# Head weights behind the first strip, the choice of extra rows ahead of the first kept block, late loads issued by GpSimd

**Profile.** The page is one execution under the profiler, slowest core; times in us unless marked ns, Lnnn a source line. Parts: engine busy times, 40 slices in busy tenths (PEclk is TensorE's granted clock), DMA queues, the critical chain, the costliest instruction groups (busy, mean ns, idle before and its releaser), DMA issues.

```text
span 261.1 us, 3007 instructions; the slowest of 8 cores (252.6 to 261.1 us)
## 1 busy us (share of the span) xinstructions
PE 214.5 (82%) x1001; PEld 175.5 (67%) x1001; DVE 170.9 (65%) x389; ACT 127.1 (49%) x231; POOL 25.3 (10%) x50
## 2 busy tenths in 40 slices
PE   0299899799999999969994698999985959996930
PEld 0199687588677788758883676888864849775720
DVE  1330799955689794795508599935699874477580
ACT  1534894777765555426216340626774114822620
POOL 8000231010121000003000000030000220000010
PEclk9999999999999999979999689999997986999595
DMA  4999399999999447747994961599857800010011
GB/s 136 282 301 334 114 310 295 339 333 309 342 312 218 118 117 126 209 139 100 205 324 110 212 209 48 122 336 245 239 147 134 246 34 0 30 50 13 0 41 53
DMA packets 19239, 47.22 MB, mean 181 GB/s; under 512 B 2176, under 2 KB 5264, under 8 KB 16784
## 3 DMA queue, kind: packets, MB, share of 16 engines
q1 hardware_dynamic: 17280, 41.44, 56.3%
q0 software_dynamic: 448, 2.62, 3.5%
q10 hardware_dynamic: 1488, 2.88, 3.4%
HBM read 46.41 MB, written 0.53 MB: 180 GB/s over the span
## 4 chain that ended last, share of the span: by engine, by line
DVE 36%; DMA 33%; PE 11%; ACT 9%; issue 6%; SPq 2%; POOL 1%; POOLq 0%; DVEq 0%; ACTq 0%
DMA t_part<-adj_t 22%; DMA a_ring<-adj 8%; DMA w_early<-w_seq 4%; DVE t_part L993 4%; DVE a_part L997 3%; PE acc L1397 3%; ACT a_part L693 3%; DVE z_lo L893 2%; ACT junk L654 2%; ACT a_part L691 2%; DVE late L862 2%; DVE v_lo L883 2%; DVE kept L864 2%; PE acc L1559 2%; DVE top_val L897 2%
## 5 line engine op out<-in xcount | busy, mean ns | idle before, releaser
L691 ACT ACTIVATE a_part<-a_part,exps 128x512 f32<-128x512 f32 (+3 forms) x40 | 26.1, 652 | 64.3 <-DVE a_part L997 63.9
L1366 PE MATMUL acc<-v_hi,late 128*128 128x512 f32 x128 | 52.4, 409 | 4.5 <-DVE v_lo L883 3.5
L1380 PE MATMUL acc<-v_hi,kept 128*128 128x512 f32 x128 | 52.7, 411 | 0.0
L1380 PE MATMUL acc<-v_lo,kept 128*128 128x512 f32 x128 | 51.8, 405 | 0.0
L1366 PE MATMUL acc<-v_lo,late 128*128 128x512 f32 x128 | 51.4, 402 | 0.0
L993 DVE SCALAR_TENSOR_TENSOR t_part<-a_part,t_part 128x512 f32<-128x512 f32 (+3 forms) x40 | 24.3, 607 | 30.8 <-DMA t_part<-adj_t 30.7
L1366 PEld LDWEIGHTS acc<-v_hi,late 128*128 128x128 f32 x128 | 25.0, 195 | 12.6 <-issue 6.4
L654 ACT ACTIVATE junk<-a_ring 128x2048 bf16<-128x2048 f32 x14 | 26.7, 1908 | 12.6 <-DMA a_ring<-adj 12.6
L1380 PEld LDWEIGHTS acc<-v_hi,kept 128*128 128x128 f32 x128 | 25.3, 198 | 5.3
L1380 PEld LDWEIGHTS acc<-v_lo,kept 128*128 128x128 f32 x128 | 25.2, 197 | 5.3
L1366 PEld LDWEIGHTS acc<-v_lo,late 128*128 128x128 f32 x128 | 25.0, 196 | 5.1
(11 more groups left out here) (252 smaller groups left out, 318.0 us busy)
## 6 DMA issues: line engine op xcount, KB each, us to landing
a_ring<-adj SPq DMA_DIRECT2D x14, 1024.0 KB, 9.5
a_part<-adj SPq DMA_DIRECT2D x28, 256.0 KB, 6.4
t_part<-adj_t SPq DMA_DIRECT2D x28, 256.0 KB, 6.3
x_tile<-x SPq DMA_DIRECT2D x16, 256.0 KB, 9.2
own_rows<-adj SPq DMA_DIRECT2D x2, 1024.0 KB, 9.4
w_early<-w_seq SPq DMA_DIRECT2D x1, 1024.0 KB, 9.4
rs_row<-rs_flat SPq DMA_DIRECT2D x1, 1024.0 KB, 13.6
w_raw<-w_seq ACTq DMA_DIRECT2D x1, 1024.0 KB, 8.7
```

The costliest lines, as they stand in the source:

```text
L691: nc.scalar.activation(t, t, ACT.Square, scale=2.0, bias=exps[:, 2:3]).then_inc(squared, 1)
L1366: mm = nc.tensor.matmul(acc[:, j, :], late_cols(k)[:, j, :], v[:, k, :], start=(k == 0 and n == 0), stop=(k == NB - 1 and n == 1))
L1380: mm = nc.tensor.matmul(acc[:, bank, :], kept[:, j, k, :], v[:, k, :], start=(k == 0 and i == 0), stop=(k == NB - 1 and i == 1))
```

**Timings so far.**

| | us |
|---|---|
| median of 3 runs | 263.23 (258.93 to 265.05) |
| profiled execution, its own time | 262.91 |
| span of the slowest core in it (core 7) | 261.1 |
| spans of all cores | 252.6 to 261.1 |
| TensorE matmul busy | 214.5 (82%) |
| VectorE busy | 170.9 (65%) |
| ScalarE busy | 127.1 (49%) |
| GpSimd busy | 25.3 (10%) |

**Computes.**

```python
# x (2048, 512), adj (2048, 2048): symmetric, normalized, with self loops
a   = (adj + adj.T) * 0.5 + I
d   = sum(a, 1) ** -0.5
y   = (adj @ (d[:, None] * a * d[None, :])) @ x      # Coefficient2 is adj
x   = layernorm(x + y)
seq = (x @ W_seq).reshape(N, 16, 32)
s   = leaky_relu(score1(seq, a1)[:, :, None] + score2(seq, a2)[:, None, :], 0.2)
p   = softmax(s + (1 - adj) * -65500.0)
h   = elu((p @ seq) @ W_out + b_out)
out = layernorm(x + h)
```

**Modification.**

- TensorE: the head weights' 16 transposes stay first, but their 32 products (`score_weights`) come after seven of the eight blocks of strip 0; strip 1's first seven blocks and the norm follow, then the eighth block of both.
- ScalarE copies the head weights' result after strip 3 instead of before strip 1, and VectorE squares them at strip 3 instead of 1.
- Strip 0's late marks get a buffer of their own (`late_first`), so marks wait for TensorE from strip 4 on. The loads of the first check pieces wait for strip 0's unit.
- Block 15 of z comes first in order instead of eighth, and z tiles change places.
- `count` comes before the first kept block and `spots` within it; `listing` before it is half through the second. On VectorE the checks are spread anew: none before the first kept block's z (3 before), 9 instead of 11 before the third's, 13 instead of 16 before the fourth's, 32 instead of 30 before the seventh's, 2 instead of 4 between the last two.
- W, W_out, the bias and the own rows of x are loaded by GpSimd instead of ScalarE; W is split into high and low part before check 27 instead of behind the last z.

```diff
--- before.py
+++ after.py
@@ -103,6 +103,7 @@
         a_ring = [at(f"a_ring{i}", (152 + 8 * i) * K, [P, N]) for i in range(3)]
         x_tile = [at(f"x_tile{u}", (128 + 2 * u) * K, [P, D]) for u in range(4)]
         late = [at(f"late{i}", (176 + 4 * i) * K, [P, LATE, P], F32R) for i in range(3)]
+        late_first = at("late_first", 192 * K, [P, LATE, P], F32R)
         a_vec = at("a_vec", 188 * K + 512, [P, 2])
         a_heads = at("a_heads", 188 * K + 544, [P, 2, HC])
         head_mask = at("head_mask", 188 * K + 576, [P, HC])
@@ -111,7 +112,7 @@
         junk = at("junk", 198 * K, [P, N], BF16)
 
 
-        z_place = {8 + n: 152 + 4 * n for n in range(4)} | {12: 176, 13: 180, 14: 128, 15: 184, 7: 132,
+        z_place = {15: 152, 9: 156, 10: 160, 11: 164, 12: 176, 13: 180, 8: 128, 14: 184, 7: 132,
                   6: 112, 5: 116, 4: 96, 3: 100, 2: 80, 1: 84, 0: 88}
         z_hi = {j: at(f"z_hi{j}", z_place[j] * K, [P, D], F32R) for j in range(NB)}
         z_lo = {j: at(f"z_lo{j}", (z_place[j] + 2) * K, [P, D], F32R) for j in range(NB)}
@@ -344,13 +345,13 @@
 
 
         left = {
-            "wosplit_hi": 1, "wosplit_lo": 1, "wo_in": 16, "b_in": 16, "bhi_ready": 1, "b_ready": 2, "y_read": ROWS,
+            "wosplit_hi": 1, "wosplit_lo": 1, "bhi_ready": 1, "b_ready": 2, "y_read": ROWS,
             "ln_step": 2 * ROWS, "var_ready": ROWS, "rstd_ready": ROWS, "x1_ready": ROWS, "x1_kept": OB, "turned": OB + CT,
             "thi": ROWS, "tlo": ROWS, "weigh_step": 10, "shifted": 1, "exp_ready": 1, "weighted": OB + 1, "h_turned": OB,
             "h_hi": OB, "h_lo": OB, "projected": OB, "elu_exp": OB, "tail_step": 4 * OB, "tail_var": OB, "rstd_step": OB,
             "out_ready": 1, "out_shift": 1, "first_ready": 1, "out_done": 0, "probs": 1, "got": 1,
         }
-        shared = {name: sem(f"way_{name}") for name in left}
+        shared = {name: sem(f"way_{name}") for name in (*left, "wo_in", "b_in")}
 
         class Path:
 
@@ -426,6 +427,8 @@
 
         near, full = Path({}), General(left)
 
+        near.wo_in = near.b_in = Signal(wx_in, 32)
+
         def rows_of(k):
             return own_rows[k] if k < OB else a_ring[(k - OB) % 3]
 
@@ -436,7 +439,7 @@
                 eng.wait_ge(ring_in[(k - OB) % 3], 16 * ((k - OB) // 3 + 1))
 
         def late_cols(k):
-            return late[(k + 2) % 3]
+            return late[(k - 1) % 3] if k else late_first
 
         def diag_block(k):
             return kept[:, k, k, :] if k < KEPT else late_cols(k)[:, k - KEPT, :]
@@ -445,8 +448,8 @@
         y_order = [*range(OB, ROWS), *range(OB)]
 
 
-        z_order = [*range(KEPT, NB), *range(KEPT - 1, -1, -1)]
-        z_bank = [*range(LATE)] + [n % 2 for n in range(KEPT)]
+        z_order = [NB - 1, *range(KEPT, NB - 1), *range(KEPT - 1, -1, -1)]
+        z_bank = [LATE - 1, *range(LATE - 1)] + [n % 2 for n in range(KEPT)]
 
         ahead = 34
 
@@ -485,6 +488,8 @@
                 k, lo, hi = chunks[c]
                 sp.dma_start(t_part[c % T_PARTS][:, 0:hi - lo], adj_tb[k][:, lo:hi]).then_inc(turned_in[c % T_PARTS], 16)
 
+
+            sp.wait_ge(unit_done, 1)
             load_part(0)
             load_turned(0)
             load_part(1)
@@ -617,9 +622,18 @@
             pool.wait_ge(block_done, 1)
             fetch(e_rows[0][:], adj, e_get[:, 0:1], e_in[0])
             fetch(e_rows[1][:], adj, e_get[:, 1:2], e_in[1])
+            pool.wait_ge(mixed, 1)
+            nc.gpsimd.dma_start(w_raw[:], w_v).then_inc(wx_in, 16)
             pool.wait_ge(mixed, 2)
+            for b in range(OB):
+                nc.gpsimd.dma_start(x_t[b][:], x_b[b]).then_inc(xo_in, 16)
             for e in range(EB):
                 fetch(x_t[OB + e][:], x, e_get[:, e:e + 1], xe_in)
+
+            pool.wait_ge(block_done, KEPT)
+            pool.wait_ge(wx_in, 16)
+            nc.gpsimd.dma_start(wo_raw[:], wo_v).then_inc(wx_in, 16)
+            nc.gpsimd.dma_start(bob[:], row_of(b_out)).then_inc(wx_in, 16)
 
             def inv_std(path, i, u):
                 pool.wait_ge(*path.var_ready(i + 1))
@@ -708,42 +722,28 @@
             lead_v(0)
             for m in range(CT):
                 keep_turned(m)
-            keep_weights()
             sum_rows(1)
             lead_v(1)
             for k in range(2, NB):
                 sum_rows(k)
                 if k >= 3:
                     lead_v(k - 1)
+                if k == 3:
+                    keep_weights()
             lead_v(NB - 1)
             act.wait_ge(consts, 6)
             for n in range(LATE):
                 lead_z(n)
-            checks(0, 2)
-            checks(2, 6)
-            checks(6, 10)
-            checks(10, 15)
-            checks(15, 18)
-            checks(18, 20)
-            act.wait_ge(mixed, 1)
-            nc.scalar.dma_start(w_raw[:], w_v).then_inc(wx_in, 16)
-            checks(20, 22)
+            checks(0, 22)
             act.wait_ge(pair_got, 1)
             nc.scalar.copy(pair_rows[:], pick_rows.rearrange("p (b i) -> p b i", i=P)).then_inc(pairs_kept, 1)
-            checks(22, 24)
-            act.wait_ge(mixed, 2)
-            for b in range(OB):
-                nc.scalar.dma_start(x_t[b][:], x_b[b]).then_inc(xo_in, 16)
-            checks(24, 29)
-            nc.scalar.copy(wa_both[:, :, 0, :], wa[:]).then_inc(wsplit_hi, 1)
-            checks(29, 30)
+            checks(22, 25)
             act.wait_ge(wx_in, 16)
             nc.scalar.copy(w_part[0][:], w_raw[:]).then_inc(wsplit_hi, 1)
-            checks(30, ahead - 1)
-            act.wait_ge(block_done, KEPT)
-            checks(ahead - 1, ahead)
-            nc.scalar.dma_start(wo_raw[:], wo_v).then_inc(near.wo_in.sem, 16)
-            nc.scalar.dma_start(bob[:], row_of(b_out)).then_inc(near.b_in.sem, 16)
+
+            act.wait_ge(mixed, 2)
+            nc.scalar.copy(wa_both[:, :, 0, :], wa[:]).then_inc(wsplit_hi, 1)
+            checks(25, ahead)
 
             def lead_out_weights(path):
                 act.wait_ge(*path.wo_in(16))
@@ -857,7 +857,7 @@
 
             def mark(k):
                 rows_here(dve, k)
-                if k >= 3:
+                if k >= 4:
                     dve.wait_ge(unit_done, k - 2)
                 nc.vector.tensor_scalar(late_cols(k)[:], rows_of(k)[:, SIDE:N].rearrange("p (j c) -> p j c", c=P),
                                         MARK, None, ALU.is_gt).then_inc(late_marked, 1)
@@ -1061,7 +1061,7 @@
                 pick(nc.vector.tensor_scalar(odd, diag_in[:], (1.0 - 1e-5) / N, None, ALU.is_lt))
                 pick(nc.vector.scalar_tensor_tensor(out=odd, in0=diag_in[:], scalar=1.0 + 1e-5, in1=odd, op0=ALU.is_gt, op1=ALU.add))
 
-            beside = {2: lambda: (take_norm(), diag_faults()), 3: split_root, 4: lambda: best(0), 5: lambda: best_at(0), 6: lambda: best(1),
+            beside = {1: diag_faults, 2: split_root, 3: take_norm, 4: lambda: best(0), 5: lambda: best_at(0), 6: lambda: best(1),
                       12: lambda: best_at(1), 14: lambda: (bounds(), validity())}
 
             for k in range(NB):
@@ -1071,7 +1071,7 @@
                     rest_v(k)
                 elif k >= 3:
                     rest_v(k - 1)
-                if k == 1:
+                if k == 3:
                     square_norms()
                 if k in beside:
                     beside[k]()
@@ -1081,45 +1081,47 @@
             nc.vector.tensor_tensor(w_z[:], dinv_s[:], root[:], ALU.mult).then_inc(wz_ready, 1)
             dve.wait_ge(wz_ready, 1)
 
-            for n in range(LATE):
+            for n in range(6):
                 rest_z(n)
-            checks(0, 3)
             mark_needed()
-            rest_z(LATE)
-            checks(3, 6)
+            for n in range(6, LATE):
+                rest_z(n)
             find_places()
             place_extra()
-            rest_z(LATE + 1)
-            checks(6, 8)
+            rest_z(LATE)
+            checks(0, 2)
             take_list()
             weigh_choice()
-            checks(8, 11)
+            checks(2, 5)
+            rest_z(LATE + 1)
+            checks(5, 9)
             rest_z(LATE + 2)
-            checks(11, 16)
+            checks(9, 13)
             rest_z(LATE + 3)
             for g in range(3):
                 mark_extra(g)
-            checks(16, 18)
+            checks(13, 16)
             for g in range(3, 6):
                 mark_extra(g)
-            checks(18, 19)
+            checks(16, 18)
             rest_z(LATE + 4)
             for g in range(6, 8):
                 mark_extra(g)
             place_pairs()
-            checks(19, 22)
+            checks(18, 21)
             take_pairs()
             rest_z(LATE + 5)
-            checks(22, 30)
-            less_diag(1)
-            rest_z(LATE + 6)
-            select_nodes()
-            checks(30, ahead)
-            less_diag(0)
-            rest_z(LATE + 7)
+            checks(21, 27)
             dve.wait_ge(wsplit_hi, 2)
```

(60 more changed lines are left out.)

**Effect.** The kernel now needs 1.8% more time.

The kernel became slower. Over 10 runs each on the same chip the median went from 260.92 us (258.20 to 265.05) to 265.15 us (262.34 to 267.82); the ratio is 1.0184, with a 95% interval of 1.013 to 1.0237.

What follows compares the result with a forecast made beforehand. The prediction held that, where the change acts first, the eight cores wait for a chain through TensorE. Terms of 4.5 + 3 + 1 = 8.5 us took 263.2 to 254.7 us; it predicted 255 us, range 250 to 260.5 us.

Steps and rivals of the forecast that it cites:

- The strip stage: First strips: strip 1's sum, marks and next loads no longer wait for the head weights' products; stage ends 4.5 us earlier.
- The extra rows: TensorE's 5.8 us wait for turned extra rows: choosing them earlier, with 13 checks instead of 16 ahead, saves about 3 us.
- The last z: TensorE's 4.2 us wait for the last blocks' z: two check pieces instead of four before the last block gain 1 us.
- a way to the other side: Later check pieces, W's split among them, delay the last z by 10 us or more: 265 us; no chance of its own.
- W's split out of the end: At the end, moving the split frees VectorE, but the own rows' matmuls end later than it, so 0 us counted.

**Why the prediction was wrong.**

The forecast was 255 us, 8.5 us below the 263.2 us that three runs of the kernel before had given; ten runs gave 260.92 us, and the changed kernel was slower instead: it took 265.15 us, ratio 1.0184 (1.013 to 1.0237).

**The main cause is the load of W_out and the bias.** Before, ScalarE issued it behind check piece 33, the last one that stands ahead of the last block of z. In the change GpSimd issues it as soon as the last kept block is done, on core 0 at 182.07 us instead of 192.5, while the last pieces' own loads are still due. One of those then took 10.00 us to land. From piece 31 to piece 33 VectorE needs 7.0 us in the changed kernel (5.3 to 9.7 over the cores) and 4.0 us on every core when GpSimd waits for piece 33 before that load, that is 3.0 us. With that one wait added the ratio is 0.9953 (0.9911 to 0.9994) instead of 1.0184, and 0.9993 instead of 1.0162 by the medians of all runs. VectorE makes the last z only behind piece 33, so z and all that follows are late by as much: TensorE's waits for z behind 180 us are 4.0 us before, 9.3 us after and 6.3 us with the added wait (medians of the cores). Up to piece 31 the changed kernel was not behind in the two profiled executions, 188.3 us against 189.1 us, though the one of before is 2.0 us longer than its median. The Trainium skill, "DMA: Bandwidth & Descriptors", section "Queues, rings and completion order", says that each DMA engine takes turns between the queues that have work, a packet at a time. By that rule, 1.25 MB from GpSimd's queue hold up the check loads of SyncE's queue though they were never in front of them, and the trace agrees: the load of 10.00 us was issued 1.2 us behind W_out's. This is the step of the prediction that failed first: it put the move of the loads to GpSimd at nothing and had no term for it. The diff showed who issues the load; what was not asked is when it goes out and what is in flight then.

**The strip stage, 4.5 us forecast.** The mechanism was right: strip 1's sum no longer waits for the head weights, and the DMA hole from 26 to 33 us was filled. The size was off. The last low part of v came 2.7 us earlier (82.9 against 85.6 us). This part alone, in the kernel before, gave a ratio of 0.9943 (0.9897 to 0.9988). The forecast carried too much of the 6.64 us of head-weight products to the end of the stage. What sets that end is not isolated by a run; in both traces the chain to it runs through the loads of the last strips and 3.7 us of masks on VectorE ahead of the last low part.

**The extra rows, 3 us forecast.** This term came to nothing: TensorE's wait for their marks grew on the slowest core from 5.8 us to 7.5 and 3.4 us, and over the cores from 6.0 to 6.4 us (medians). The list of these rows was ready 9.7 us earlier (106.2 against 115.9), but the marks stand behind check pieces on VectorE, and piece 12 ran at 134.8 us in both kernels. The first mark came 3.1 us earlier (137.5 against 140.6), hardly more than the strip stage gave. Three pieces fewer ahead of the marks were used up by the pieces' later start, 99.0 against 93.3 us: until a piece is done no buffer comes free, and the DMA engines moved 12 GB/s from 90 to 100 us on core 7, 101 GB/s before. Then VectorE stood still for TensorE's list of the chosen rows, 3.80 us from 102.3 us on core 7. This new order is a second cost of the change, shown less firmly than the first: with the first three pieces put back ahead the ratio was 1.0074 (1.0009 to 1.0139) instead of 1.0184, but the medians of all runs hardly moved; with W_out's load late in both, it went from 0.9953 to 0.9896, and the mean span of all cores from 255.1 to 252.5 us on one chip. How much the order took in all can be estimated from the kernel with the strip stage's part alone, where piece 31 ran at 182.5 us, 5.8 us earlier than in the changed kernel; some 2 us of that may be the chip, since the kernel before took 258.96 us there. The gain of the strip stage had thus been spent before W_out's load came in.

**The last z, 1 us gain forecast.** It came 4.6 us later, for the most part by the main cause. The prediction had named a way to the other side, check pieces that start late with W's split among them and a last z 10 us late or more, for 265 us. That this is nearly the measured time is luck: the delay was 4.6 us, the pieces were not late at piece 31, and W's split was no cost. Right in it is that TensorE works at half clock behind that wait (granted clock 0.50 from 198 to 210 us on core 7).

**W's split out of the end, 0 us forecast, since the own rows' matmuls were thought to end later.** That step was wrong too. Behind the last z VectorE runs nearly without idle time up to the own rows' sum (0.44 us on the core looked at). With the split put back there the kernel took 267.89 us, ratio 1.034 (1.0251 to 1.0429), and that stretch 11.6 instead of 9.2 us on core 0. In the change the marking of the chosen nodes, 2.2 us, took the split's place behind the last z, so the stretch from the last low part of z to the own rows' sum stayed nearly as long: on core 7 9.50 us before (198.19 to 207.69 us) and 9.19 us after (203.57 to 212.76).

The change does hold gains: with W_out's load behind piece 33 and the first three pieces ahead it takes 259.41 us against 261.63, ratio 0.9896 (0.9843 to 0.9949). The strip stage's part alone gave 0.9943; by the medians of all runs it is 0.989 against 0.9915 for the repaired whole. So it is not shown that the rest of the change is worth anything. Left open: the ratio moves by 2.3 points with W_out's load, about 6 us of 261, while the medians move by 1.7 points, 4.4 us, and the traces show 3.0 us between pieces 31 and 33. The two ratios were measured on different chips, and their intervals allow 4 to 8 us. Nor is it isolated why TensorE, with that load late, still waits 2.3 us longer for z than before.

**What to carry to other kernels.**

When a load moves to another engine, its issue time moves too: find in the trace what it was queued behind, and which loads on the path are in flight at its new time. A wait for the data that it must not delay can be worth more than an early start; here nothing read W_out until 34 us after its issue on the slowest core (191.4 to 225.5 us). Look twice at an order in which the work that frees load buffers waits for a long chain on another engine: on core 7 the DMA engines fell from 101 to 12 GB/s for 10 us by it. Before an engine is called off the path, look whether it has idle time between the last input and the first output.

**What was not expected of the hardware.**

TensorE fell to its lower clock in the waits for z in both kernels and stayed there longer after the change, and yet the slowest core made up most of its delay behind it. On core 7 the windows from 192 us (window us, length, PE busy with its count, granted clock, DMA share, GB/s) read after the change:

```profile
192.00:198.00 6.00, 2.76 (x11) 0.91 0.96 306
198.00:204.00 6.00, 1.14 (x3) 0.50 0.80 262
204.00:210.00 6.00, 5.62 (x13) 0.50 0.17 59
210.00:216.00 6.00, 5.81 (x28) 0.95 0.01 3
```

and before it:

```profile
192.00:198.00 6.00, 2.77 (x13) 1.00 0.36 61
198.00:204.00 6.00, 5.00 (x15) 0.72 0.87 167
204.00:210.00 6.00, 5.39 (x27) 1.00 0.78 257
210.00:216.00 6.00, 3.46 (x15) 0.78 0.01 2
```

After the change, with 1.14 us of matmuls from 198 to 204 us the granted clock was 0.50, that is 1.2 of 2.4 GHz, and it stayed there while the last `mix` ran, to 210 us. The own rows' sum did not wait for that: it started when VectorE was free, at 212.76 us, 5.1 us later than before (207.69). The tail's products of the own rows then read in the chain, before:

```profile
212.54 2.33 PE acc L1559 x8
214.87 3.31 PE acc L1568 x16
218.18 2.42 PE acc L1559 x8
```

and after:

```profile
217.61 1.70 PE acc L1574 x8
219.30 1.74 PE acc L1583 x16
221.04 1.44 PE acc L1574 x8
```

They took 8.06 us before, at a granted clock of 0.58, and 4.88 us after, at 1.00. So 3.2 us of the 5.1 us were made up here, and the span is 1.8 us longer. Ahead of them TensorE was busy for 3.19 of 6.30 us before (206.20 to 212.50) and for 2.96 of 4.75 us after (212.85 to 217.60); that this kept the clock up was not tried by itself. The Trainium skill, "TensorE: Matmul & The Clock Gate", section "What's actually happening", says that the slow clock is the default and that activity releases it; the windows agree.

The second thing is how flat the DMA load can look while it matters: from 192 to 198 us the engines moved 306 GB/s after and 61 GB/s before. The busier row is the slower kernel, since much of what was moved then, W_out and the bias, was not what the path waited for.
